# Sparse attention: the residual addition as a matmul, and two chunks' statistics on ScalarE

## What was changed

Three things. For the first seven batches the tokens are added in PSUM, as one more matmul of each output tile with the identity, and ScalarE copies the sum over the tokens; the last batch is still added by VectorE. The sums and the squared deviations of the first two sorted chunks are taken by ScalarE, two steps and one step ahead of the step in which VectorE had taken them; GpSimd makes the variance of them. `SUMS_A0` is empty, so the branches for it, in three functions, don't run.

```diff
@@ pe_a0_o
                 e.matmul(ebank(b)[:, t * P:t * P + P], mixt[:, t * P:t * P + P], cst("a0_wo"), start=True, stop=False)
                 e.matmul(ebank(b)[:, t * P:t * P + P], aT[:, t * P:t * P + P], wo1, start=False, stop=False)
+                if b < B - 1:
+
+                    e.matmul(ebank(b)[:, t * P:t * P + P], cst("ident"), x[:, b * S + t * P:b * S + t * P + P],
+                             start=False, stop=False)
                 i = e.matmul(ebank(b)[:, t * P:t * P + P], cst("ones"), cst("a0_bo"), start=False, stop=True)
@@ ScalarE
+        def act_a0_x(e, b):
+            e.wait_ge(A["o"], b + 1)
+            e.activation(x[:, b * S:b * S + S], ebank(b)[:, 0:S], ACT.Copy).then_inc(A["x"], 1)
...
+        def act_sums(e, m):
+            e.wait_ge(A["x"], 2 * (m.c + 1))
+            after(e, R["xn"], m.q - 3)
+            after(e, s_sc, 16 * 2 * GT * m.scattered)
+            for t in range(CT):
+                i = e.activation(xnS[:, m.tile(t)], x[:, m.tile(t)], ACT.Copy, scale=-1.0 / D,
+                                 accum_out=mvM[m.q % 4][:, 2 * t:2 * t + 1])
+            i.then_inc(R["stats"], 1)
+
+        def act_squares(e, m):
+            e.wait_ge(R["stats"], 2 * m.q + 1)
+            for t in range(CT):
+                i = e.activation(xnS[:, m.tile(t)], x[:, m.tile(t)], ACT.Square, bias=mvM[m.q % 4][:, 2 * t:2 * t + 1],
+                                 accum_out=statsM[m.q % 4][:, t:t + 1])
+            i.then_inc(R["stats"], 1)
@@ act_a0
+                if b > 0 and r == 5:
+                    act_a0_x(e, b - 1)
...
+                if a + 2 in NORM_A0 and NORM_A0[a + 2] < 2:
+                    act_sums(e, S1.parts[NORM_A0[a + 2]])
+                elif a + 1 in NORM_A0 and NORM_A0[a + 1] < 2:
+                    act_squares(e, S1.parts[NORM_A0[a + 1]])
@@ a0_steps (VectorE)
-            if 2 <= b <= 6 and r == 0:
-                dve_a0_x(e, b - 2)
-                yield
-            elif b >= 6 and r == 7:
-                dve_a0_x(e, b - 1)
-                yield
-            if a in NORM_A0:
+            if a in NORM_A0 and NORM_A0[a] == 2:
                 yield from stats_steps(e, S1.parts[NORM_A0[a]])
                 yield
@@ GpSimd
+        def pool_var(e, m):
+
+            e.wait_ge(R["stats"], 2 * m.q + 2)
+            e.tensor_scalar(rstdM[m.q % 4][:, CT:], statsM[m.q % 4][:, 0:CT], 1.0 / D, LN_EPS, ALU.mult,
+                            ALU.add).then_inc(R["mv"], 1)
@@ pool_a0
                 if a in NORM_A0:
+                    if NORM_A0[a] < 2:
+                        pool_var(e, S1.parts[NORM_A0[a]])
                     pool_rstd(e, S1.parts[NORM_A0[a]])
```

More of the change, by code:

```diff
@@ L616, in build @@
         RANK_A0 = {32: 0, 48: 1, 58: 2}
+        SUMS_A0 = {}
         SCATTER_A0 = {33 + n: (n, n + 1) for n in range(8)}
@@ L1170, in act_a0_pT, with act_a0_sums, act_a0_squares @@
             e.activation(pT[:, a % 2 * 2 * S:(a % 2 + 1) * 2 * S], bank[6 + a % 2][:, :], ACT.Copy).then_inc(A["pT"], 1)
+        def act_a0_x(e, b):
+            e.wait_ge(A["o"], b + 1)
+            e.activation(x[:, b * S:b * S + S], ebank(b)[:, 0:S], ACT.Copy).then_inc(A["x"], 1)
+        def act_a0_sums(e, b):
+            e.wait_ge(M["x"], 2 * (b - 1))
+            after(e, A["nmr"], 2 * b)
+            for t in range(2):
+                i = e.activation(xn[:, (2 + t) * P:(3 + t) * P], x[:, b * S + t * P:b * S + t * P + P], ACT.Copy, scale=-1.0 / D,
+                                 accum_out=mv[:, t:t + 1])
+            i.then_inc(A["stats"], 1)
+        def act_a0_squares(e, b):
+            e.wait_ge(A["stats"], 2 * b - 2)
+            for t in range(2):
+                i = e.activation(xn[:, (2 + t) * P:(3 + t) * P], x[:, b * S + t * P:b * S + t * P + P], ACT.Square, bias=mv[:, t:t + 1],
+                                 accum_out=mv[:, 2 + t:3 + t])
+            i.then_inc(A["stats"], 1)
+        def act_sums(e, m):
[12 more added lines that the diff above has]
+            i.then_inc(R["stats"], 1)
         def act_a0_aT(e, b):
@@ L1229, in act_a0 @@
                         act_a0_gate(e, b + 1)
+                if b > 0 and r == 5:
+                    act_a0_x(e, b - 1)
+                if a + 2 in SUMS_A0:
+                    act_a0_sums(e, SUMS_A0[a + 2])
+                elif a + 1 in SUMS_A0:
+                    act_a0_squares(e, SUMS_A0[a + 1])
+                if a + 2 in NORM_A0 and NORM_A0[a + 2] < 2:
+                    act_sums(e, S1.parts[NORM_A0[a + 2]])
+                elif a + 1 in NORM_A0 and NORM_A0[a + 1] < 2:
+                    act_squares(e, S1.parts[NORM_A0[a + 1]])
                 if r == 7:
@@ L2212, in pool_gather @@
                 e.indirect_dma_start(yg[:, y:y + D], None, ys[:, :], at(posg[g.p], g.order[t], k)).then_inc(s_g[t % GY], 16)
+        def pool_var(e, m):
+            e.wait_ge(R["stats"], 2 * m.q + 2)
+            e.tensor_scalar(rstdM[m.q % 4][:, CT:], statsM[m.q % 4][:, 0:CT], 1.0 / D, LN_EPS, ALU.mult,
+                            ALU.add).then_inc(R["mv"], 1)
         def pool_a0_rstd(e, b):
+            if b in SUMS_A0.values():
+                e.wait_ge(A["stats"], 2 * b - 1)
+                e.tensor_scalar(rstd[:, CT:CT + 2], mv[:, 2:4], 1.0 / D, LN_EPS, ALU.mult, ALU.add).then_inc(A["veps"], 1)
+                e.wait_ge(A["veps"], b + 1)
+                e.tensor_tensor(rstd[:, 0:2], rstd[:, CT:CT + 2], mhalf[:, 0:2], ALU.pow).then_inc(A["rstd"], 1)
+                e.wait_ge(A["rstd"], b + 1)
+                e.tensor_tensor(rstd[:, 2:4], mv[:, 0:2], rstd[:, 0:2], ALU.mult).then_inc(A["nmr"], 2)
+                return
             e.wait_ge(A["mv"], b + 1)
```

## The computation

```python
def _L0_attn_ref(x, Wq, bq, ...):        # 8 batches, 256 tokens, 8 heads
    ...
    scores = jnp.einsum('bhqd,bhkd->bhqk', Q, K) * scale
    thr = jax.lax.top_k(scores, k)[0][..., k - 1:k]        # k = 25
    masked = jnp.where(scores >= thr, scores, -jnp.inf)
    probs = jax.nn.softmax(masked, axis=-1)
    attn = jnp.einsum('bhqk,bhkd->bhqd', probs, V)
    ...
    mixed = gate * distilled + (1.0 - gate) * attn
    return mixed @ Wo.T + bo
x = x + _L0_attn_ref(_layernorm(x, axis=-1), ...)
x = x + 0.5 * _L0_ffn_ref(_layernorm(x, axis=-1), ...)
```

## Where the time went without the edit

| what | before |
|---|---|
| median of 3 runs (lowest to highest) | 1036.17 us (1036.01 to 1037.22) |
| the profiled execution's own time, and its span | 1037.61 us, 1035.8 us |
| TensorE matmul, weight load: busy | 950.6 us (92%), 729.2 us (70%) |
| VectorE busy | 779.8 us (75%) |
| ScalarE busy | 575.9 us (56%) |
| GpSimd busy | 460.1 us (44%) |
| mean granted TensorE clock | 0.825 of full speed |

### Profiler output for the unedited kernel

The page is one execution under the profiler, slowest core; times in us unless marked ns, Lnnn a source line. Parts: engine busy times, 40 slices in busy tenths (PEclk is TensorE's granted clock), DMA queues, the critical chain, the costliest instruction groups (busy, mean ns, idle before and its releaser), DMA issues.

```text
span 1035.8 us, 18279 instructions
## 1 busy us (share of the span) xinstructions
PE 950.6 (92%) x5092; PEld 729.2 (70%) x5092; DVE 779.8 (75%) x3092; ACT 575.9 (56%) x1313; POOL 460.1 (44%) x538
## 2 busy tenths in 40 slices
PE   5989988999899998976999999989999999988993
PEld 3668866778687787756996677866666666667872
DVE  5865899999989999996455974547878786875243
ACT  3447754554555544532765554867767767663531
POOL 2630069987667857856002753013702040152034
PEclk9999965555555555555999999999999999999997
DMA  9966413000410000004675315630100000005852
GB/s 309 314 226 204 138 37 141 16 14 11 90 14 11 11 1 6 14 9 130 201 230 175 100 52 160 203 105 21 42 1 1 1 22 1 1 30 158 261 163 72
DMA packets 63460, 95.66 MB, mean 92 GB/s; under 512 B 12144, under 2 KB 41984, under 8 KB 63232
## 3 DMA queue, kind: packets, MB, share of 16 engines
q1 hardware_dynamic: 46272, 71.94, 23.3%
q0 software_dynamic: 6144, 12.60, 4.0%
q10 hardware_dynamic: 10944, 9.97, 2.8%
HBM read 69.94 MB, written 30.83 MB: 97 GB/s over the span
## 4 chain that ended last, share of the span: by engine, by line
PE 39%; POOL 4%; issue 3%; DVE 3%; ACT 2%; DMA 1%; SPq 1%; POOLq 0%; ACTq 0%; DVEq 0%
PE bank L805 8%; PE bank L409 6%; PE bank L790 5%; PE bank L422 4%; PE bank L366 4%; PE bank L378 3%; PE bank L780 3%; PE bank L774 2%; POOL xsc L2196 2%; POOL yg L2212 2%; PE bank L397 1%; DMA xb<-xsc 1%; PE bank L323 1%; PE bank L766 1%; DVE exb L1949 0%
## 5 line engine op out<-in xcount | busy, mean ns | idle before, releaser
L2212 POOL DMA_INDIRECT yg<-ys,posg x96 | 95.6, 996 | 142.4 <-issue 69.8
L1823 DVE MAX8 vb<-sg 128x8 f32<-128x256 f32 x384 | 142.9, 410 | 0.0
L1853 POOL TENSOR_SCALAR vb<-sS,vb 128x256 f32<-128x256 f32 x126 | 115.9, 934 | 51.9 <-DVE vb L1823 51.9
L2196 POOL DMA_INDIRECT xsc<-xnS,posu x96 | 96.9, 1009 | 47.5 <-issue 24.5
L556 PEld LDWEIGHTS bank<-kn,qn 128*128 128x128 f32 x512 | 112.2, 321 | 1.5 <-ACT qn L1170 1.5
L409 PE MATMUL bank<-xbT,ws 128*128 128x256 f32 x456 | 113.0, 385 | 0.0
L556 PE MATMUL bank<-kn,qn 128*128 128x17 f32 x512 | 106.6, 349 | 1.0 <-ACT qn L1170 1.0
L1164 ACT ACTIVATE hb<-sS,negm 128x256 f32<-128x256 f32 x128 | 58.0, 503 | 87.9 <-POOL negm L2228 86.8
L1825 DVE MATCH_REPLACE8 sg<-vb,sg 128x256 f32<-128x256 f32 x256 | 102.3, 405 | 0.0
L1859 POOL TENSOR_TENSOR hb<-vb,hb 128x512 f32<-128x512 f32 x63 | 80.1, 1271 | 42.9 <-ACT hb L1164 33.5
L366 PE MATMUL bank<-xnT,ws 128*128 128x512 f32 x192 | 93.9, 619 | 0.8 <-ACT xnT L978 0.8
(11 more groups left out here) (225 smaller groups left out, 1920.9 us busy)
## 6 DMA issues: line engine op xcount, KB each, us to landing
ws<-tab_m SPq DMA_DIRECT2D x46, 450.0 KB, 3.8
ws<-tab_m SPq DMA_DIRECT2D x54, 321.0 KB, 3.5
xb<-xsc SPq DMA_DIRECT2D x76, 128.0 KB, 3.0
ys<-ysb ACTq DMA_DIRECT2D x76, 128.0 KB, 3.4
xsc<-qn SPq DMA_DIRECT2D x3, 2048.0 KB, 16.3
pk<-packed SPq DMA_DIRECT2D x1, 3209.0 KB, 10.8
tab_m<-packed SPq DMA_DIRECT2D x5, 512.0 KB, 11.8
ws<-packed SPq DMA_DIRECT2D x8, 256.0 KB, 4.6
```

What stands on the lines that cost most here:

```text
L1823: e.max(m8s[:, m:m + 8], s).then_inc(A["tk"], 1)
L1853: i = e.tensor_scalar(msk[:, n * S:n * S + S], sS[:, s:s + S], m[:, n, TOPK - 1:TOPK], None, ALU.is_ge)
L2196: e.indirect_dma_start(xsc[:, :], at(posu[g.p], t, k), xnS[:, g.tile(t)], None).then_inc(s_sc, 16)
L2212: e.indirect_dma_start(yg[:, y:y + D], None, ys[:, :], at(posg[g.p], g.order[t], k)).then_inc(s_g[t % GY], 16)
```

## Forecast, written ahead of the run

VectorE was taken to pace the sparse attention. Of 4.8 us taken off it, about 2 would be lost mid-attention and about 2.6 remain; their share plus part of the rest made 3.2: 1033.0 us, range 1029.8 to 1036.2.

## Timing with the edit

Run time stayed within half a per cent, up by 0.49%.

The changed kernel is slower: 1043.11 us, the median of 21 runs (1037.69 to 1048.48), beside 1037.17 us for the kernel before in the same rounds (1035.05 to 1041.41). The medians lie 5.9 us apart; the ratio over all runs is 1.0049, with a 95% interval of 1.0036 to 1.0062, which is 5.1 us, and this figure is used from here on. The profiled execution took 1045.01 us with a span of 1041.7 us; the one of before had 1035.8 us.

What follows compares the result with a forecast made beforehand.

Steps and rivals of the forecast that it cites:

- The failed step: Sparse attention after 325 us: four additions and one chunk's statistics off VectorE, about 2.6 us, remain as gain.
- the crowded middle: Attention from 300 to 325 us, TensorE busy all through at half clock: the gain so far, about 2 us, is lost.
- The sum's own terms: Attention: off VectorE additions 2.2, row statistics 1.6, aggregations and tiny operations 1.0 us; on TensorE fourteen matmuls, 5.9 us.
- Off the path: ScalarE's seven copies and sixteen passes in the attention cost nothing: it is half idle, and a transpose awaits ScalarE anyway.
- The way to a slower end: TensorE paces the attention's first half, searches pushed back, ScalarE's bursts delay exponentials: about 1039 us; chance of slower 0.12.
- two terms of 2.5 us each: In the slower end: six extra matmuls in the attention's first half (2.5 us), and as much again later.

## Afterwards

### Why the prediction was wrong

It forecast 1033.0 us, a gain of 3.2; the kernel became 5.1 us slower (1043.11 us beside 1037.17 in the medians, ratio 1.0049). Two places make up the loss, each about half of it: **the attention ends 2 us later, because the time taken off VectorE came back as waits for what GpSimd, TensorE and ScalarE make of its searches, and in the dense unit behind it TensorE runs for 13.7 us at half clock instead of 3.4.**

- **The failed step: behind the crowded middle, from 325 us on, VectorE alone sets the pace, so that work taken off it there (2.6 us of the 4.8) comes off the time one for one, and the matmuls put on TensorE cost nothing there.** VectorE was busy 10.00 us in 10 at the end, and still it was not alone in setting the pace. A search is followed by GpSimd's selection, TensorE's transposes and products and ScalarE's copies, and VectorE needs their result two or three steps later. TensorE had hardly any room either, and not only up to 325 us: in the kernel before it was busy for 99.6 of the 100 us from 225 to 250 and from 275 to 350 us, at a granted clock of 0.50 or 0.51. Over the whole attention 5.3 us were taken off VectorE; 2.0 us of that came back because other operations of VectorE took longer (why was not tried), and it waited 5.0 us more. So the last of the 64 searches started 2.0 us later, counted from the first.
- **Where the gain went.** Gains are seen and then lost within two steps: at step 41 the changed kernel has gained 1.7 us through the statistics of one chunk, and at step 43 VectorE stands 1.86 us for the product of TensorE and has lost 1.95. After 325 us there came waits of 1.86, 2.36 and 1.57 us, where the kernel before had one of 1.45; so nothing of the 2.6 us was kept.
- **Who held it there.** The prediction looked at TensorE alone and missed GpSimd. In step 40 GpSimd works through selection, scatter, two inverse standard deviations (powers of 0.72 and 1.03 us) and the new variance with hardly a pause, before the next search's maximum can go on to ScalarE; in the kernel before, the same powers stood there as closely (349.49 to 352.40 us), so the searches came earlier and the selections did not. With those powers replaced by cheap operations the 1.86 us fell to 0.12. Leaving out one matmul of four in the outputs gave back 0.7 us of the attention's lateness, relieving GpSimd 0.9 us, both together 4.4 us, with the last search 2.4 us earlier than in the kernel before. So these two engines held the searches. That they do it in turn, so that relieving one hands the wait to the other, would explain why both bring more than their sum; but these are single executions whose clock also differs, and it is not shown. The waits of 2.36 and 1.57 us ended with ScalarE, which had itself stood 2.82 and 3.13 us for TensorE shortly before.
- **The sum's own terms were nearly right.** Taken off VectorE: 4.8 us forecast, 5.3 measured. Each matmul of 0.42 us at half clock came in at 0.42 to 0.43. "Off the path" was wrong for ScalarE's copy: VectorE waited 1.6 us for one, since it needs those tokens for the third chunk's statistics.
- **No term for the clock.** TensorE stands idle for 0.48 and 1.67 us near 595 and 597 us, in the kernel before for 0.44 and 1.67, and then the granted clock falls to half (1.2 GHz). Before, it was back after 3.4 us; in the changed kernel's profiled execution it stayed for 13.7 us, through transposes and matmuls of 8 columns and on into those of 512, and TensorE went from 1.15 to 5.8 us behind. Four matmuls that nobody reads, put into the two gaps, kept the clock up there and took the ratio from 1.0049 to 1.0020, with the attention unchanged; the same in the kernel before changed nothing clear (0.9997). So 2.7 of the 5.1 us hang on it, give or take 2.4, and in the profiled execution 4.6. The Trainium skill, "TensorE: Matmul & The Clock Gate", section Terms, puts the penalty at the time at a reduced clock times one minus its share: by that an estimate of (13.7 - 3.4) x 0.5 = 5.2 us here, and the trace, with 4.6, about agrees.
- **The way to a slower end** that was named, TensorE pacing the first half, 1039 us, had part of the mechanism and of the size (2 us), without GpSimd and without the clock. Its two terms of 2.5 us each would make 1041 us, not 1039.
- **What stays open:** why the clock stays down so long in the changed kernel. Being late at the gaps does not order it. In the profiled executions TensorE came there 1.15 us late in the changed kernel (13.7 us at half clock), 0.4 us late where VectorE was only delayed by extra work in step 57 (3.4 us), 1.7 us late with the additions alone moved (none, behind gaps of 0.36 and 1.67 us) and 2.8 us late with the statistics alone moved (3.4 us). The delayed kernel took 1039.11 us, with three executions of ten as long as the changed kernel's usual ones; whether these had the long stretch was not seen. Nor was ScalarE's share in the attention measured by itself: the kernel with the statistics alone (1038.37 us, ratio 1.0006) also had its additions earlier, and they waited for TensorE.

### What to carry to other kernels

An engine that is busy to the last tenth can still be one of several in a loop that each stand a fraction of a microsecond from setting the pace: before work is moved off it, read what the others do in that very step, and ask at which wait, two or three steps on, the gain would be given back. Read short idle times of TensorE together with the granted clock behind them: much the same two gaps were followed here by no fall, by 3.4 us and by 13.7 us at half clock, and a few matmuls in the gaps are a cheap way to find out what hangs on it.

### What was not expected of the hardware

- The same kernel's executions lie apart, and the granted clock with them: of the 23 of the changed kernel, sixteen took 1041.9 us or more at a mean granted clock of 0.821 to 0.827, and the other seven 1037.5 to 1040.1 us at 0.828 to 0.830.
- The clock fell to half behind two idle times of TensorE of only 0.48 and 1.67 us; with matmuls in them it stayed at 1.00. With the additions alone moved it stayed at 1.00 too, behind 0.36 and 1.67 us of idle time.
- A VectorE product on 128x64 took 0.21 us in one place of the kernel before and 1.08 us in the same place of the changed one; what it met there was not tried.
